# Attention column sums: adding the other rows' exponentials and making the reciprocal diagonal on GpSimd instead of VectorE

## The chip, the cores and the metric

The kernel runs on all 8 cores of one Trainium2 chip, the same program on each core, with no traffic between cores. Core c computes one half (1024 rows) of the output of batch c // 2; for the attention it holds all 2048 rows of its batch, its own half first. The metric is the device time of the slowest core in microseconds (us), the median over runs.

## The reference

```python
xn = _layernorm(x, axis=-1)
# attention, 16 heads of 128, per batch of 2048 rows
w = (xn @ W.T)                       # per head: 2048 x 128
q, k, v = rms_norm(w, g1), rms_norm(w, g2), rms_norm(w, g3)
att = q @ k.T / sqrt(128)            # 2048 x 2048 per head
score = softmax(att, axis=-1) + softmax(att, axis=-2)
s = (score @ v) @ W
# feed-forward with int8 weights, 2048 -> 8192 -> 2048
g = silu(ffn(xn))
return x + s * g
```

x is 4 x 2048 x 2048, float32. q, k and v are one projection with three gains, so with the gains in one operand the matrix of exponentials is symmetric up to the gain; its row sums and its column sums are the same set of numbers, and only one exponential per element of the needed part is taken.

## The kernel before

There are three stages. The first (about 0 to 430 us) normalizes x, turns it with TensorE, projects it and stores the normalized heads in DRAM. The second (430 to 1005 us) is the attention. The third (1005 us to the end) makes the output projection and the feed-forward with a fast scheme for 2 x 2 blocks of products.

The attention runs over h = 0 to 16, one head and one step of delay. In step h TensorE makes the scores of head h and the value products of head h-1. The scores come in NSLOT = 24 slots n (`SLOTS`, L62): a slot is 128 rows (block rb) against 1024 columns, two matmuls of 512 columns into one of two pairs of PSUM banks, and ScalarE takes the exponential of it with a row sum as a by-product (L692). Sixteen slots keep their exponentials in the ring E of NE = 20 tiles (own half of the columns; slots 0, 2, .. 14 for the blocks 8 to 15, called "kept" 0 to 7, and slots 16 to 23 for the blocks 0 to 7); eight slots (1, 3, .. 15) only want the row sum and write to the scratch escr.

The row sums of the own blocks lack the columns of the other half. These are taken as column sums of the kept blocks 8 to 15: seven adds put the first eight kept tiles of a head together in `pre` (L468, L472), and eight narrow matmuls with a vector of ones finish the sum (L281), into PSUM. They stand in TensorE's order behind slot n = 19. Then `totals(h)` (L402 to L420) on VectorE adds the parts (Sc), takes the reciprocal (rS), and makes `diag`, eight 128 x 128 diagonal matrices with the reciprocals on them, as a product of the identity and rS. TensorE multiplies them by ones (L261, behind slot 4 of the next head) so that each column's reciprocal stands in every partition, and VectorE copies that from PSUM to `rbc` (L460). Then each kept tile of the head is scaled in place, E = (rbc + rS) * E (L477, called "es" in the table), 16 a head, and TensorE uses scaled tile k behind slot 8 + k of the next head (L273). GpSimd (POOL) only multiplies the turned keys of the head after the next by the gains (`turned_times_gains`, L855 to L860, into rnTq).

The order on VectorE is written out in the table HEAD_WORK (L67): the adds of head h ("pre", k) are mixed with the scalings of head h-1 ("es", k). Ahead of them stand `totals(h-1)`, `take_y(h-2)` (L424, from PSUM) and the copy to rbc; behind them the sums of the output's halves (`moving_sums_of_y`, and in steps 2 to 6 `moving_sums_of_x`, L449).

Waits that matter: the exponential of kept tile k of head h goes into the ring slot of tile k - 4 of head h-1 and so waits for that one's product (`pv_done`); in TensorE's order the scores of slot n + 1 stand behind the value product of slot n, which waits for its scaled tile (`scaled`).

Of the kernel before, what the change touches and what calls it, by code (L numbers as in the profile page):

```python
# [12 lines left out]
ALU = mybir.AluOpType  # L13
# [3 lines left out]
NH = 16  # L17
# [39 lines left out]
def last_down(t):  # L57
# [5 lines left out]
NSLOT = len(SLOTS)  # L63
KEPT = [rb for rb, own in SLOTS if own]
NE = 20

HEAD_WORK = ([("pre", 1), ("pre", 2), ("pre", 3), ("es", 0), ("es", 1), ("pre", 4), ("es", 2), ("es", 3), ("pre", 5),  # L67
              ("es", 4), ("es", 5), ("pre", 6), ("es", 6), ("es", 7), ("pre", 7)] + [("es", k) for k in range(8, 16)])


def kept_slot(k):

    return SLOTS.index((KEPT[k], True))
# [13 lines left out]
def build():  # L87
# [21 lines left out]
    def sb(name, shape, dtype, off):  # L109
        return nc.alloc_sbuf_tensor_at(name, shape, dtype, offset=base + off)  # L110
# [11 lines left out]
    E = sb("E", [128, NE, 1024], BF16, 112 * KB)  # L122
# [5 lines left out]
    pre = sb("pre", [128, 1024], BF16, 180 * KB)  # L128
    diag = sb("diag", [128, 8, 128], BF16, 188 * KB)
# [19 lines left out]
    rS = [sb(f"rS{i}", [128, 16], F32, sml + 512 + 64 * i) for i in range(2)]  # L149
# [5 lines left out]
    ident = sb("ident", [128, 128], BF16, sml + 1536)  # L155
# [7 lines left out]
    with ExitStack() as ctx:  # L163
        PS = ctx.enter_context(nc.psum_tensor("PS", [128, 4096], F32))
        sem = {n: ctx.enter_context(nc.semaphore(n)) for n in SEMAPHORES}
# [28 lines left out]
        def pe(t):  # L194
# [46 lines left out]
            for h in range(NH + 1):  # L241
                for n in range(NSLOT):
                    if h < NH:
                        rb, own = SLOTS[n]
                        o = 1024 * (n % 2)
                        if n == 0:
                            t.wait_ge(turned_ld[h % 2], 16 * (h // 2 + 1))
                            t.wait_ge(sem["rnTq_set"], h + 1)
                        if NSLOT * h + n >= 2:
                            t.wait_ge(sem["exp_done"], NSLOT * h + n - 1)  # L250
                        for c in range(2):
                            i0 = 512 * c + (0 if own else 1024)
                            mm = t.matmul(PS[:, o + 512 * c:o + 512 * (c + 1)], rnTq[h % 2][:, 128 * rb:128 * (rb + 1)],  # L253
                                          rnT[h % 2][:, 0, i0:i0 + 512], start=True, stop=True)
                        mm.then_inc(sem["att_done"], 1)
                    if h >= 1 and n == 4:
                        t.wait_ge(sem["diag_set"], h)
                        if h >= 2:
                            t.wait_ge(sem["rbc_set"], h - 1)
                        for c in range(2):  # L260
                            mm = t.matmul(PS[:, 3072 + 512 * c:3584 + 512 * c], ones[:, :], diag[:, 4 * c:4 * c + 4, :],  # L261
                                          start=True, stop=True)
                        mm.then_inc(sem["spread_done"], 1)
                    if h >= 1 and 8 <= n:
                        k = n - 8
                        e = 16 * (h - 1) + k
                        if k == 0:
                            t.wait_ge(v_ld[(h - 1) % 2], 16 * ((h - 1) // 2 + 1))
                            if h >= 2:
                                t.wait_ge(sem["y_set"], h - 1)  # L270
                        t.wait_ge(sem["scaled"], e + 1)
                        for c in range(2):
                            mm = t.matmul(PS[:, 2048 + 512 * c:2560 + 512 * c], vh[(h - 1) % 2][:, KEPT[k], :],  # L273
                                          E[:, e % NE, 512 * c:512 * (c + 1)], start=(k == 0), stop=(k == 15))
                        mm.then_inc(sem["pv_done"], 1)
                    if h < NH and n == 19:
                        t.wait_ge(sem["pre_set"], 7 * (h + 1))
                        if h >= 1:
                            t.wait_ge(sem["rbc_set"], h)
                        for c in range(8):  # L280
                            mm = t.matmul(PS[:, 3072 + c:3073 + c], pre[:, 128 * c:128 * (c + 1)], ones[:, 0:1],  # L281
                                          start=True, stop=True)
                        mm.then_inc(sem["cs_done"], 1)
# [69 lines left out]
        def dve(v):  # L353
# [48 lines left out]
            def totals(h):  # L402

                i = h % 2
                v.wait_ge(sem["exp_done"], NSLOT * (h + 1))
                v.wait_ge(sem["cs_done"], h + 1)
                if h >= 1:
                    v.wait_ge(sem["rs_set"], h)
                v.tensor_tensor(Sc[:, 0:8], S1[i][:, 0:8], PS[:, 3072:3080], ALU.add).then_inc(sem["own_set"], 1)
                v.tensor_tensor(Sc[:, 8:16], S1[i][:, 8:16], S2[i][:, 8:16], ALU.add).then_inc(sem["all_set"], 1)  # L410
                v.wait_ge(sem["own_set"], h + 1)
                v.wait_ge(sem["all_set"], h + 1)
                if h >= 2:
                    v.wait_ge(sem["scaled"], 16 * (h - 1))
                v.reciprocal(rS[i][:, :], Sc[:, :]).then_inc(sem["rs_set"], 1)
                v.wait_ge(sem["rs_set"], h + 1)
                if h >= 1:
                    v.wait_ge(sem["spread_done"], h)
                v.tensor_tensor(diag[:, :, :], bass.AP(ident, 0, [[128, 128], [0, 8], [1, 128]]),
                                bass.AP(rS[i], 0, [[16, 128], [1, 8], [0, 128]]), ALU.mult).then_inc(sem["diag_set"], 1)  # L420

            def take_y(h):
                v.wait_ge(sem["pv_done"], 16 * (h + 1))
# [27 lines left out]
            for h in range(NH + 1):  # L451
                if h >= 1:
                    totals(h - 1)
                if h >= 2:
                    take_y(h - 2)
                if h >= 1:
                    v.wait_ge(sem["spread_done"], h)
                    if h >= 2:
                        v.wait_ge(sem["scaled"], 16 * (h - 1))
                    v.tensor_copy(rbc[:, :], PS[:, 3072:4096]).then_inc(sem["rbc_set"], 1)  # L460
                for what, k in HEAD_WORK:
                    if what == "pre" and h < NH:
                        e = 16 * h + k
                        v.wait_ge(sem["exp_done"], NSLOT * h + kept_slot(k) + 1)
                        if k == 1:
                            if h >= 1:
                                v.wait_ge(sem["cs_done"], h)
                            v.tensor_tensor(pre[:, :], E[:, (e - 1) % NE, :], E[:, e % NE, :],  # L468
                                            ALU.add).then_inc(sem["pre_set"], 1)
                        else:  # L470
                            v.wait_ge(sem["pre_set"], 7 * h + k - 1)
                            v.tensor_tensor(pre[:, :], pre[:, :], E[:, e % NE, :], ALU.add).then_inc(sem["pre_set"], 1)  # L472
                    elif what == "es" and h >= 1:
                        e = 16 * (h - 1) + k
                        if k == 0:
                            v.wait_ge(sem["rbc_set"], h)
                        v.scalar_tensor_tensor(E[:, e % NE, :], rbc[:, :], rS[(h - 1) % 2][:, KEPT[k]:KEPT[k] + 1],  # L477
                                               E[:, e % NE, :], ALU.add, ALU.mult).then_inc(sem["scaled"], 1)
                if h >= 2:
                    moving_sums_of_y(h - 2)  # L480
                if 2 <= h <= 6:
                    moving_sums_of_x(h - 2)
# [345 lines left out]
        def pool(g):  # L828
# [26 lines left out]
            def turned_times_gains(h):  # L855
                g.wait_ge(turned_ld[h % 2], 16 * (h // 2 + 1))
                if h >= 2:
                    g.wait_ge(sem["att_done"], NSLOT * (h - 1))
                g.tensor_scalar(rnTq[h % 2][:, :], rnT[h % 2][:, 0, :], gv[:, 2:3], 1.0,  # L859
                                ALU.mult, ALU.mult).then_inc(sem["rnTq_set"], 1)  # L860
# [1 line left out]
            g.wait_ge(sem["gq_set"], 2)  # L862
            turned_times_gains(0)
            for h in range(NH + 1):
                if h == 0:
                    turned_times_gains(1)
                    continue
                if h + 1 < NH:
                    turned_times_gains(h + 1)
            g.wait_ge(sem["pv_done"], 16 * NH)  # L870
            load_weights(1)
            for q, (kind, t4, idx) in enumerate(QUADS):
# [109 lines left out]
```

## Time and profile before

| | before |
|---|---|
| median of 3 runs | 2312.77 us (2310.28 to 2360.32) |
| the profiled execution | 2310.31 us |
| its span, slowest core (core 3) | 2308.8 us |
| spans of the 8 cores | 2297.1 to 2308.8 us |
| core 3, busy: TensorE / VectorE / ScalarE / GpSimd | 1947.1 / 1450.7 / 884.9 / 351.4 us |
| attention, 430 to 1005 us, busy: the same | 391.0 / 484.1 / 442.2 / 37.7 us of 575 |
| granted TensorE clock in the attention, as a share of full speed | 0.89 |

A profile's page names an instruction by line, engine, operation and its tiles, output first. DVE is VectorE, ACT ScalarE, PE TensorE, POOL GpSimd. A busy time includes what an instruction waits for once it has been started, so one that takes longer than its equals was held up inside. All rows further down are of core 3 where no other core is named.

### The profile page before, as it was taken

To read this page: it belongs to the slowest core of one execution; us is meant where nothing else is said; L and a number is where in the kernel's file an instruction comes from. 1 tells how busy PE (TensorE), PEld (TensorE's weight loads), DVE (VectorE), ACT (ScalarE), POOL (GpSimd) and SP (SyncE) were. 2 spreads that over 40 slices of the span, in tenths; PEclk is the share of its full clock that TensorE was granted. 3 is DMA by queue.
4 is the path that set the end of the run, shared out by engine and by line. 5 is a ranking of instruction groups with operands and counts; after the bars stand their busy time and mean duration, and the time that the engine had idled before them with its cause. 6 is when DMAs were issued, how large, how long until landed. Compare 5 with 4: busy or idle time off the path is not lost.

```text
span 2308.8 us, 28295 instructions; the slowest of 8 cores (2297.1 to 2308.8 us)
## 1 busy us (share of the span) xinstructions
PE 1947.1 (84%) x8546; PEld 808.2 (35%) x8546; DVE 1450.7 (63%) x1810; ACT 884.9 (38%) x1442; POOL 351.4 (15%) x324
## 2 busy tenths in 40 slices
PE   1687787666766766689999999999999999999985
PEld 0233333111211211224444444444444444444432
DVE  0122222179988888875676655767667676677777
ACT  2355554578878878701222112121111210112222
POOL 1000000000000001001111111112421124211255
PEclk9788888699989999979999999999999999999998
DMA  9421110211012121036222344223852238522386
GB/s 200 93 73 64 73 64 28 46 28 37 19 37 37 20 36 37 10 64 138 105 79 92 114 178 148 91 92 114 268 165 92 92 105 267 176 92 90 130 277 233
DMA packets 100737, 236.81 MB, mean 103 GB/s; under 512 B 70896, under 2 KB 70896, under 8 KB 77040
## 3 DMA queue, kind: packets, MB, share of 16 engines
q1 hardware_dynamic: 83440, 117.56, 17.5%
q0 software_dynamic: 17152, 117.45, 16.5%
q8 instruction: 75, 1.23, 0.2%
q14 instruction: 70, 0.57, 0.1%
HBM read 146.91 MB, written 46.14 MB: 84 GB/s over the span
## 4 chain that ended last, share of the span: by engine, by line
PE 66%; DVE 11%; ACT 10%; issue 6%; DMA 5%; POOL 1%; ACTq 0%; DVEq 0%; SPq 0%; POOLq 0%
PE PS L325 51%; PE PS L225 11%; DVE E L477 7%; ACT E L692 6%; DMA whT<-wt_in 3%; ACT escr L692 2%; DVE pre L472 2%; PE PS L273 1%; DMA pio<-part_dram 1%; PE PS L253 1%; DVE rmsS L380 1%; ACT PS L642 1%; ACT xnT_t L665 1%; ACT XO L665 0%; DMA raw<-wq_in 0%
## 5 line engine op out<-in xcount | busy, mean ns | idle before, releaser
L325 PE MATMUL PS<-XO,sums 128*128 128x512 bf16 x2560 | 574.1, 379 | 0.0
L325 PEld LDWEIGHTS PS<-XO,sums 128*128 128x128 bf16 x2560 | 250.5, 98 | 302.1
L253 PE MATMUL PS<-rnT,rnTq 128*128 128x512 bf16 x768 | 252.5, 413 | 76.5 <-ACT E L692 42.3
L692 ACT ACTIVATE E<-PS,shift 128x1024 bf16<-128x1024 f32 x256 | 285.0, 1116 | 76.0 <-PE PS L273 43.1
L477 DVE SCALAR_TENSOR_TENSOR E<-rbc,rS,E 128x1024 bf16<-128x1024 bf16 x256 | 312.3, 1277 | 0.1
L325 PE MATMUL PS<-FO,sums 128*128 128x512 bf16 x1280 | 290.5, 381 | 0.9 <-DVE sums L491 0.8
L273 PE MATMUL PS<-E,vh 128*128 128x512 bf16 x512 | 173.6, 424 | 115.3 <-DVE E L477 115.1
L325 PE MATMUL PS<-XO,raw 128*128 128x512 bf16 x1024 | 241.9, 379 | 0.0
L705 ACT COPY ws_k<-PS 128x512 f32<-128x512 f32 x104 | 61.0, 586 | 454.9 <-PE PS L325 454.9
L701 ACT COPY m2k<-PS 128x512 f32<-128x512 f32 x104 | 60.8, 585 | 413.6 <-PE PS L325 413.6
L546 DVE TENSOR_TENSOR u_t<-PS,m2k 128x512 f32<-128x512 f32 x104 | 71.7, 689 | 193.5 <-PE PS L325 176.0
L325 PEld LDWEIGHTS PS<-FO,sums 128*128 128x128 bf16 x1280 | 125.8, 98 | 154.6 <-issue 5.7
L859 POOL TENSOR_SCALAR rnTq<-rnT,gv 128x2048 bf16<-128x2048 bf16 x16 | 37.1, 2317 | 812.3 <-DMA rnT<-w_dram 780.1
L225 PE MATMUL PS<-whT,XO 128*128 128x512 bf16 x512 | 137.1, 436 | 26.2 <-DMA whT<-wt_in 18.8
L692 ACT ACTIVATE escr<-PS,shift 128x1024 bf16<-128x1024 f32 x128 | 143.1, 1118 | 39.9 <-PE PS L253 39.6
L850 POOL DMA_DIRECT2D raw<-wq_in x96 | 54.7, 570 | 625.2 <-DVE sums L491 584.5
L380 DVE TENSOR_REDUCE rmsS<-PS 128x8 f32<-128x1024 f32 x32 | 39.2, 1225 | 165.3 <-ACT PS L642 165.3
L325 PEld LDWEIGHTS PS<-XO,raw 128*128 128x128 bf16 x1024 | 100.2, 98 | 120.8
L253 PEld LDWEIGHTS PS<-rnT,rnTq 128*128 128x128 bf16 x768 | 65.6, 100 | 219.1 <-issue 183.9
L325 PE MATMUL PS<-FO,raw 128*128 128x512 bf16 x512 | 124.0, 384 | 19.3 <-ACT m2k L701 19.3
L225 PE MATMUL PS<-whT,xnT_t 128*128 128x512 bf16 x512 | 130.0, 421 | 7.4 <-ACT xnT_t L665 7.4
L491 DVE TENSOR_TENSOR sums<-raw 128x2048 bf16<-128x2048 bf16 x104 | 129.0, 1240 | 4.6 <-DMA raw<-wq_in 4.2
(106 smaller groups left out, 2054.2 us busy)
## 6 DMA issues: line engine op xcount, KB each, us to landing
raw<-wq_in POOLq DMA_DIRECT2D x96, 1024.0 KB, 5.1
part_dram<-pio SPq DMA_DIRECT2D x24, 1024.0 KB, 6.0
pio<-part_dram SPq DMA_DIRECT2D x24, 1024.0 KB, 9.3
x_t<-x_in SPq DMA_DIRECT2D x16, 1024.0 KB, 5.9
whT<-wt_in POOLq DMA_DIRECT2D x8, 1024.0 KB, 17.5
raw<-ws_in POOLq DMA_DIRECT2D x8, 1024.0 KB, 10.5
w_dram<-rn_t SPq DMA_DIRECT2D x16, 512.0 KB, 2.7
vh<-w_dram SPq DMA_DIRECT2D x16, 512.0 KB, 5.1
```

Source lines behind the costliest of these rows:

```text
L225: mm = t.matmul(PS[:, pofs + 512 * n: pofs + 512 * (n + 1)], lhsT, whT[:, k, 1024 * fh + 512 * n: 1024 * fh + 512 * (n + 1)], start=(k == ...
L253: mm = t.matmul(PS[:, o + 512 * c:o + 512 * (c + 1)], rnTq[h % 2][:, 128 * rb:128 * (rb + 1)], rnT[h % 2][:, 0, i0:i0 + 512], start=True, ...
L273: mm = t.matmul(PS[:, 2048 + 512 * c:2560 + 512 * c], vh[(h - 1) % 2][:, KEPT[k], :], E[:, e % NE, 512 * c:512 * (c + 1)], start=(k == 0), ...
L325: mm = t.matmul(quad_bank(q, b), lhsT, mov[:, MOVING[m], k, :], start=(k == 0 and m in (1, 2, 3, 7)), stop=(k == 7), skip_group_check=(m i ...
L380: v.reduce_sum(rmsS[:, 8 * fh:8 * (fh + 1)], bass.AP(PS, 3072, [[4096, 128], [128, 8], [1, 128]]), axis=AX.X).then_inc(sem["w_red"], 1)
L477: v.scalar_tensor_tensor(E[:, e % NE, :], rbc[:, :], rS[(h - 1) % 2][:, KEPT[k]:KEPT[k] + 1], E[:, e % NE, :], ALU.add, ALU.mult).then_inc ...
L491: v.tensor_tensor(cb[:, 0:2, :], rw[:, 0:3:2, :], bass.AP(rw, 1024, [[4096, 128], [0, 2], [1, 1024]]), ALU.add).then_inc(sem["comb_set"], 1)
L546: v.tensor_tensor(u_t[:, :], quad_bank(q, R_BANK), m2k[:, :], ALU.subtract).then_inc(sem["u_set"], 1)
L692: s.activation(dst, PS[:, o:o + 1024], AF.Exp, bias=shift[:, :], scale=1.0, accum_out=total).then_inc(sem["exp_done"], 1)
L701: s.copy(m2k[:, :], quad_bank(q, S_BANK)).then_inc(sem["m2_kept"], 1)
L705: s.copy(ws_k[:, :], quad_bank(q, S_BANK)).then_inc(sem["ws_kept"], 1)
L850: g.dma_start(out=raw[q % 2][:, :, :], in_=wq_in[q - FIRST_FFN, :, :, :]).then_inc(raw_ld[q % 2], 16)
```

## The change

GpSimd takes over two things from VectorE: the seven adds into pre of each head, and the product that makes diag (for head h-1, ahead of the adds of head h). `turned_times_gains` for the next head moves from the start of a step to a place behind the fourth add. VectorE keeps the totals, the reciprocal, the copy to rbc and the 16 scalings, which now follow each other without anything between. The narrow matmuls of the column sums move from behind slot 19 to behind slot 21.

```diff
-HEAD_WORK = ([("pre", 1), ("pre", 2), ("pre", 3), ("es", 0), ("es", 1), ("pre", 4), ("es", 2), ("es", 3), ("pre", 5),
...
@@ TensorE
-                    if h < NH and n == 19:
+                    if h < NH and n == 21:
                         t.wait_ge(sem["pre_set"], 7 * (h + 1))
@@ VectorE, totals
                 v.reciprocal(rS[i][:, :], Sc[:, :]).then_inc(sem["rs_set"], 1)
                 v.wait_ge(sem["rs_set"], h + 1)
-                if h >= 1:
-                    v.wait_ge(sem["spread_done"], h)
-                v.tensor_tensor(diag[:, :, :], bass.AP(ident, 0, [[128, 128], [0, 8], [1, 128]]),
-                                bass.AP(rS[i], 0, [[16, 128], [1, 8], [0, 128]]), ALU.mult).then_inc(sem["diag_set"], 1)
@@ VectorE, steps
-                for what, k in HEAD_WORK:
-                    if what == "pre" and h < NH:
...
-                            v.tensor_tensor(pre[:, :], pre[:, :], E[:, e % NE, :], ALU.add).then_inc(sem["pre_set"], 1)
-                    elif what == "es" and h >= 1:
+                for k in range(16):
+                    if h >= 1:
@@ GpSimd
             for h in range(NH + 1):
-                if h == 0:
-                    turned_times_gains(1)
+                if h >= 1:
+                    i = (h - 1) % 2
+                    g.wait_ge(sem["rs_set"], h)
+                    if h >= 2:
+                        g.wait_ge(sem["spread_done"], h - 1)
+                    g.tensor_tensor(diag[:, :, :], bass.AP(ident, 0, [[128, 128], [0, 8], [1, 128]]),
+                                    bass.AP(rS[i], 0, [[16, 128], [1, 8], [0, 128]]),
+                                    ALU.mult).then_inc(sem["diag_set"], 1)
+                if h == NH:
                     continue
-                if h + 1 < NH:
-                    turned_times_gains(h + 1)
+                for k in range(1, 8):
+                    e = 16 * h + k
+                    g.wait_ge(sem["exp_done"], NSLOT * h + kept_slot(k) + 1)
+                    if k == 1:
+                        if h >= 1:
+                            g.wait_ge(sem["cs_done"], h)
+                        g.tensor_tensor(pre[:, :], E[:, (e - 1) % NE, :], E[:, e % NE, :],
+                                        ALU.add).then_inc(sem["pre_set"], 1)
+                    else:
+                        g.wait_ge(sem["pre_set"], 7 * h + k - 1)
+                        g.tensor_tensor(pre[:, :], pre[:, :], E[:, e % NE, :], ALU.add).then_inc(sem["pre_set"], 1)
+                    if k == 4 and h + 1 < NH:
+                        turned_times_gains(h + 1)
```

On VectorE, a step of the attention before (from the reciprocal of a head on; the number behind a name is that of the buffer):

```order
L415 RECIPROCAL rS_105<-Sc 128x16
L419 TENSOR_TENSOR diag<-ident,rS_105 128x1024
L424 TENSOR_SCALAR YO<-PS,gv 128x2x512
L460 CAST rbc<-PS 128x1024
L468 TENSOR_TENSOR pre<-E 128x1024
L472 TENSOR_TENSOR pre<-pre,E 128x1024 x2
L477 SCALAR_TENSOR_TENSOR E<-rbc,rS_105,E 128x1024 x2
L472 TENSOR_TENSOR pre<-pre,E 128x1024
L477 SCALAR_TENSOR_TENSOR E<-rbc,rS_105,E 128x1024 x2
```

The same place with the change (L459 is the scaling that was L477):

```order
L412 RECIPROCAL rS_105<-Sc 128x16
L417 TENSOR_SCALAR YO<-PS,gv 128x2x512
L453 CAST rbc<-PS 128x1024
L459 SCALAR_TENSOR_TENSOR E<-rbc,rS_105,E 128x1024 x16
L426 TENSOR_TENSOR YO<-YO 128x512
```

The product of diag and all adds are gone from this queue, and the sixteen scalings stand in one piece.

On GpSimd, from the first weights' load into the attention, before:

```order
L848 DMA raw_70<-ws_in 128x4096
L859 TENSOR_SCALAR rnTq_61<-rnT_59,gv 128x2048
L859 TENSOR_SCALAR rnTq_62<-rnT_60,gv 128x2048
L859 TENSOR_SCALAR rnTq_61<-rnT_59,gv 128x2048
L859 TENSOR_SCALAR rnTq_62<-rnT_60,gv 128x2048
```

The same place with the change (L841 is the gains' product, L863 and L867 the adds, L852 diag):

```order
L830 DMA raw_70<-ws_in 128x4096
L841 TENSOR_SCALAR rnTq_61<-rnT_59,gv 128x2048
L863 TENSOR_TENSOR pre<-E 128x1024
L867 TENSOR_TENSOR pre<-pre,E 128x1024 x3
L841 TENSOR_SCALAR rnTq_62<-rnT_60,gv 128x2048
L867 TENSOR_TENSOR pre<-pre,E 128x1024 x3
L852 TENSOR_TENSOR diag<-ident,rS_105 128x1024
L863 TENSOR_TENSOR pre<-E 128x1024
```

Each head now puts eight TENSOR_TENSOR instructions of 1024 columns into this queue beside the one product of gains, which stands behind the fourth add.

## Rows read from the trace of the kernel before

**Rows 1.** Windows, one head of the attention: busy us and instructions of each engine
```profile
607.00:641.00 34.00, 22.60 (x91) 6.77 (x90) 31.11 (x32) 27.44 (x49) 2.17 (x2) 0.95 0.15 31
```

**Rows 2.** Single lines: durations ns min/median/max, first and last start us
```profile
L409 DVE TENSOR_TENSOR Sc<-S,PS x16: 150/163/165, 462.5 to 978.1; 128x8 f32<-128x8 f32 x16
L472 DVE TENSOR_TENSOR pre<-pre,E x96: 679/692/2405, 439.5 to 966.3; 128x1024 bf16<-128x1024 bf16 x96
```

**Rows 3.** Timeline, VectorE, one step: start us, us, instruction [idle before <-releaser]
```profile
598.84 2.28 DVE L449 TENSOR_TENSOR XO<-XO 128x4096 bf16<-128x4096 bf16 x1
...
601.87 1.23 DVE L419 TENSOR_TENSOR diag<-ident,rS 128x1024 bf16<-128x1024 bf16 x1 [0.17 <-DVE rS L415]
...
604.64 1.23 DVE L460 CAST rbc<-PS 128x1024 bf16<-128x1024 f32 x1 [0.35 <-PE PS L261]
...
607.85 1.78 DVE L472 TENSOR_TENSOR pre<-pre,E 128x1024 bf16<-128x1024 bf16 x1 [0.59 <-ACT E L692]
609.56 2.47 DVE L477 SCALAR_TENSOR_TENSOR E<-rbc,rS,E 128x1024 bf16<-128x1024 bf16 x2
...
623.20 9.65 DVE L477 SCALAR_TENSOR_TENSOR E<-rbc,rS,E 128x1024 bf16<-128x1024 bf16 x8
```

**Rows 4.** Timeline, ScalarE, the same step
```profile
599.91 1.11 ACT L692 ACTIVATE E<-PS,shift 128x1024 bf16<-128x1024 f32 x1
...
607.54 1.14 ACT L692 ACTIVATE escr<-PS,shift 128x1024 bf16<-128x1024 f32 x1
...
612.08 1.11 ACT L692 ACTIVATE E<-PS,shift 128x1024 bf16<-128x1024 f32 x1 [3.31 <-PE PS L273]
...
634.16 1.11 ACT L692 ACTIVATE E<-PS,shift 128x1024 bf16<-128x1024 f32 x1
```

**Rows 5.** Timeline, TensorE, the same step
```profile
603.87 0.59 PE L261 MATMUL PS<-diag,ones 128*128 128x512 bf16 x2
...
610.98 1.01 PE L273 MATMUL PS<-E,vh 128*128 128x512 bf16 x2 [2.56 <-DVE E L477]
...
613.49 0.68 PE L253 MATMUL PS<-rnT,rnTq 128*128 128x512 bf16 x2
...
628.64 0.34 PE L281 MATMUL PS<-ones,pre 128*128 128x1 bf16 x8
```

**Rows 6.** Timeline, GpSimd, the same step
```profile
606.62 2.48 POOL L859 TENSOR_SCALAR rnTq<-rnT,gv 128x2048 bf16<-128x2048 bf16 x1 [31.63 <-DMA rnT<-w_dram]
```

**Rows 7.** Timeline of core 4, GpSimd and VectorE, a later head
```profile
917.35 2.13 POOL L859 TENSOR_SCALAR rnTq<-rnT,gv 128x2048 bf16<-128x2048 bf16 x1 [34.08 <-DMA rnT<-w_dram]
...
917.55 4.19 DVE L477 SCALAR_TENSOR_TENSOR E<-rbc,rS,E 128x1024 bf16<-128x1024 bf16 x2
```

**Rows 8.** Timeline of the feed-forward, GpSimd first, then VectorE
```profile
1597.59 1.26 POOL L887 TENSOR_TENSOR u_t<-u_t,pio 128x512 f32<-128x512 f32 x1 [6.87 <-DVE u_t L546]
1598.82 2.24 POOL L891 TENSOR_TENSOR vp_t<-v_t,pio 128x512 f32<-128x512 f32 x1
...
1604.16 1.26 POOL L902 TENSOR_TENSOR vw_t<-vp_t,w_t 128x512 f32<-128x512 f32 x1 [1.86 <-DVE w_t L569]
...
1598.22 1.72 DVE L491 TENSOR_TENSOR sums<-raw 128x2048 bf16<-128x2048 bf16 x1
1599.86 1.75 DVE L493 TENSOR_TENSOR sums<-raw 128x1024 bf16<-128x1024 bf16 x1
...
1604.47 0.67 DVE L599 TENSOR_TENSOR pio<-PS,u_t 128x512 f32<-128x512 f32 x1
```

**Rows 9.** Single lines on GpSimd and VectorE: durations ns min/median/max
```profile
L859 POOL TENSOR_SCALAR rnTq<-rnT,gv x16: 1966/2208/3840, 430.0 to 918.6; 128x2048 bf16<-128x2048 bf16 x16
L879 POOL TENSOR_TENSOR pio<-pio,sin x28: 1142/1146/1156, 2186.8 to 2286.2; 128x512 f32<-128x512 f32 x28
L491 DVE TENSOR_TENSOR sums<-raw x104: 1211/1215/2195, 1005.8 to 2275.1; 128x2048 bf16<-128x2048 bf16 x104
L493 DVE TENSOR_TENSOR sums<-raw x104: 676/683/1761, 1007.0 to 2276.3; 128x1024 bf16<-128x1024 bf16 x104
```

More of the change, by code:

```diff
@@ L65 @@
 NE = 20
-HEAD_WORK = ([("pre", 1), ("pre", 2), ("pre", 3), ("es", 0), ("es", 1), ("pre", 4), ("es", 2), ("es", 3), ("pre", 5),
-              ("es", 4), ("es", 5), ("pre", 6), ("es", 6), ("es", 7), ("pre", 7)] + [("es", k) for k in range(8, 16)])
 def kept_slot(k):
@@ L460, in dve @@
                     v.tensor_copy(rbc[:, :], PS[:, 3072:4096]).then_inc(sem["rbc_set"], 1)
-                for what, k in HEAD_WORK:
-                    if what == "pre" and h < NH:
[L463 to L471, printed above, removed]
-                            v.tensor_tensor(pre[:, :], pre[:, :], E[:, e % NE, :], ALU.add).then_inc(sem["pre_set"], 1)
-                    elif what == "es" and h >= 1:
+                for k in range(16):
+                    if h >= 1:
                         e = 16 * (h - 1) + k
```

## The prediction

> **What bounds the kernel now.** I read the page first (the attention is a quarter of the span), then the table of windows for one head, then the timelines of the three engines over one step, and last the places where GpSimd and VectorE are busy at the same time. In a head of the attention VectorE is busy for 31.1 of 34 us, ScalarE for 27.4, TensorE for 22.6, GpSimd for 2.2 [rows 1]. The totals of a head start at 462.5 us for the first and at 978.1 for the last of 16, so a head takes 515.6 / 15 = 34.4 us [rows 2].
>
> The step from 599.91 to 634.16 shows where they go. ScalarE takes slots 0 to 7 at (607.54 - 599.91) / 7 = 1.09 us each; slot 8 starts only at 612.08, held for 3.31 us by a value product [rows 4]. That product started at 610.98, the moment after the first scaled tile [rows 5], and VectorE began to scale at 609.56, though rbc was there at 604.64 + 1.23 = 605.87: in between lie three adds and their wait for exponentials [rows 3]. From there on VectorE sets the pace: two scalings and an add by turns, then eight scalings in 9.65 us, 1.20 each, ending at 632.85; the last exponential follows and the next head's slot 0 starts at 634.16, 1.31 us behind the last scaling [rows 3, 4]. So the attention is bound by VectorE's chain rS, diag, rbc, 16 scalings, with the adds mixed in.
>
> **What the change removes.** Seven adds a head, 0.69 us each by their median [rows 2], and diag, 1.23 us [rows 3]. If nothing else happened, the scalings would run from 605.87 for 16 x 1.20 = 19.1 us to 625.0, the head would end at 626.3, 7.9 us earlier than 634.16; ScalarE's own bound is 24 x 1.09 = 26.2 us, just the same. That is the gain that the change has in sight. It is off the path only if GpSimd can work beside VectorE.
>
> **What it adds: work on something the two engines share.** The trace shows what happens when GpSimd reads SBUF while VectorE runs an instruction with two SBUF tensors as inputs. In the step above the gains' product started at 606.62 and took 2.48 us to 609.10; it takes 1.97 when alone [rows 6, 9]. The add at 607.85, 0.69 by its median, took 1.78 and ended at 609.63, half a microsecond after GpSimd had finished [rows 3]. On core 4 the product ran from 917.35 to 919.48, and two scalings started at 917.55 ended at 921.74: 4.19 us where a pair takes 2.47, and after GpSimd's end just 2.26 us were left, the whole of the pair's own work [rows 7, 3]. In the feed-forward it goes to and fro: u_t 1597.59 to 1598.85 on GpSimd; the sums of VectorE, 1.21 alone, end at 1599.94; vp_t, 1.26 its kind alone, ends at 1601.06 after 2.24; the next sums, 0.68 alone, end at 1601.61 [rows 8, 9]. The four take 4.02 us, their own times add up to 4.41. One waits until the other is finished, in both directions, and a change of hands saves about 0.13 us of an instruction's own start. An instruction of VectorE with one input in PSUM is not held: 0.67 us in the middle of vw_t [rows 8]. The scaling has two SBUF inputs (rbc and E), and so has every add now on GpSimd. So the work does not leave the path; it stays on it at GpSimd's price.
>
> The Trainium skill, SBUF — State Buffer, section "Who interferes with whom", says the same of the pair of ports that the two engines share: a VectorE instruction with two SBUF inputs and a GpSimd one that reads SBUF exclude each other for the whole instruction, whatever the amount of data. By that rule alone every microsecond of GpSimd's adds beside the scalings is added to the head, as in the sum below; a reading in which they run side by side would give the 7.9 us of gain instead.
>
> **The price of an add on GpSimd** of 128 x 1024 bf16 does not stand in the trace. From below: the one-input product of 2048 bf16 columns takes 1.97 us alone, half of that is 1.0. From above: two of the 512-column float32 sums at 1.26, 2.5 us [rows 8, 9]. The nearest row is a two-input product of 512 columns with one input in bf16, 1.15 us [rows 9]; two of these less one start of 0.13 are 2.15, and I take that. The Trainium skill, GPSIMD Engine Reference, section "Elementwise — side-by-side cycle accounting", gives 4497 ns for a two-input add of 2048 float32 columns; half of it, 2.25 (an estimate from that page), would make the sum below 9 us longer.
>
> **The sum for one head.** diag: GpSimd starts it at about 601.8 and ends at 604.0, where VectorE ended at 603.10. TensorE's product of it stood behind slot 4 and started at 603.87 [rows 5], so it comes some 0.1 to 0.3 us later than before, which I leave at nothing for a head without a delay ahead of its totals. The copy to rbc reads PSUM and isn't held; it still ends at 605.9. Until then GpSimd has made add 1 (its exponentials, slots 0 and 2, are there). From 605.9 the two take turns without a gap: one of them always has work, VectorE with its scalings, GpSimd with adds 2 to 7 and the gains' product. That is 16 x 1.20 = 19.1, plus 1.97, plus 6 x 2.15 = 12.9, less 2 x 0.13 for each of seven turns = 1.8: 32.2 us, so the last scaling ends at 638.1 where it ended at 632.85. 5.2 us a head more, for 15 heads 78 us.
>
> The other parts. In five steps a sum over x (2.28 us, to 601.12) holds the totals back by 1.1 us behind ScalarE's end at 599.91 [rows 3, 4]; before, slot 4 hid this; now a diag that is 0.9 us longer shows, and add 1 ends later: 0.7 us x 5 = 3.5. The last step has no exponentials and no adds, and diag lies bare on its path: 2.15 - 1.23 = 0.9, say 1. TensorE's clock: after 2.56 us of idle time a pair took 1.01 us where others take 0.59, and the three pairs from 610.98 to 613.49 came 0.84 us apart, so a slot of two pairs takes 1.67 us (the lower of its two levels, 1.2 GHz); the one at 613.49 took 0.68 and was faster again [rows 5]. Slots that are 2 to 3.5 us apart leave such gaps in each turn; that is hidden while VectorE is waited for, but at the start of the last eight scalings a slot of 1.67 meets a pace of 1.20 for two or three slots. 0 to 1 us a head, I take 0.5: 7 us. Head 0 has adds and no scalings: its second add started at 439.5 [rows 2], so from about 437 seven of them and the gains' product are 7 x 2.15 + 2 = 17 us, done at 455 or so, and slot 21 comes about three slots before the totals of 462.5, at 459: nothing. The move to slot 21 itself costs nothing while add 7 ends well before the last scaling. The feed-forward is not touched. Sum: 78 + 3.5 + 1 + 7 = 90 us on this execution's 2310.3, which stands 2.5 us under the median: 2400 us.
>
> **The rivals.** (1) The exclusion as above: 2350 to 2450 over its unknowns. An add of 2.5 us gives 6 x 0.35 x 15 = 32 more; turns that save nothing 27 more; an add of 1.6 gives 50 less. 0.66. (2) An add in bf16 is so fast that it comes out even. The head is as long as before when an add takes 2.15 - 5.2 / 6 = 1.3 us; the lower bound of 1.0 gives 6 x 1.15 = 6.9 less, -1.7 a head, 2310 - 26 + 12 = 2296. Between 1.0 and 1.6 the time is 2296 to 2350, within 2% of before (about what a measurement can tell here). For it speaks only the one-input row; against it that every two-input row on GpSimd takes 1.15 us or more for half the columns. 0.16. (3) Faster: the exclusion doesn't hold for the scalings and these adds, since they differ in form from what the rows show. Then scalings and exponentials give 26.4 us a head, but GpSimd's chain of 17 us from 604 ends at about 623, a microsecond behind slot 21, so 27.5: 6.9 x 15 = 103 us less, 2207. It decides if a scaling keeps 1.28 us while an add runs beside it. Against it is core 4's pair [rows 7]. 0.08. (4) GpSimd gets the worse of the turns, VectorE going twice or more for each add, and add 7 comes so late that the column sums at slot 21 hold the end. From the sums at 628.64 behind slot 19 to the next head's 634.16 were 5.5 us [rows 5, 4]; two slots later 3.1 are left, against 1.3 behind the last scaling. If both end together the head is 1.8 us longer still, 27 in all: 2427, and up to 2450 with a clock that stays low. It decides when fewer than two scalings are left behind add 7. 0.10.
>
> **The numbers.** Slower by over 2% is (4) and nearly all of (1): 0.76. Within 2%: (2), 0.16. Faster: (3), 0.08. The range from 2345 to 2445 leaves out (3), most of (2) and the top end of (1) and (4), about 0.25 with (2)'s upper edge taken in.
>
> **What would show it.** In the profile after: scalings that took 1.28 us should show durations of 3 us and more wherever an add is under way, about seven to nine of 16 a head, and adds on GpSimd of 2.15 us alone and up to 4.6 held; VectorE's busy time in the attention should rise though it has fewer instructions, and the totals should be 39.5 to 41 us apart instead of 34.4. The exponential of slot 8 should start earlier than before (about 611, the first scaling no longer behind three adds) and the following ones later. The column sums should not be waited for. If scalings stay at 1.28 us beside adds, (3) is true and the time falls; if adds take 1.0 to 1.5, it is (2); if TensorE idles at the column sums until the last add, (4).

## The result, and the profile after

| | before | changed |
|---|---|---|
| undisturbed executions | 2310.3 and 2312.8 us | 2389.9, 2390.5 and, beside the four of the next row, 2398.3 us |
| median of all runs | 2336.55 us (4) | 2416.03 us (4) |
| ratio of undisturbed runs | | 1.0352, 95% interval 1.0302 to 1.0402 |
| span of the slowest core in the profile | 2308.8 us | 2388.4 us |

The change makes the kernel 3.5% slower. The medians also hold executions in which the cores of one die ran at a lower clock; all comparisons here are of undisturbed ones. Lines of the changed kernel have moved: L406 is the first sum of the totals, L459 the scaling, L863 and L867 the adds, L852 diag, L841 the gains' product, L453 the copy to rbc, L270 the value product.

The page of the changed kernel (core 7), engines' busy time, and the groups of the scaling and of the adds from its fifth part (busy us, mean ns | idle before):

```profile
PE 1995.1 (84%) x8546; PEld 817.1 (34%) x8546; DVE 1531.6 (64%) x1682; ACT 887.0 (37%) x1442; POOL 668.9 (28%) x452
L459 DVE SCALAR_TENSOR_TENSOR E<-rbc,rS,E 128x1024 bf16<-128x1024 bf16 x256 | 496.4, 2011 | 1.7
L867 POOL TENSOR_TENSOR pre<-pre,E 128x1024 bf16<-128x1024 bf16 x96 | 247.7, 2580 | 68.4 <-ACT E L674 63.8
```

VectorE has 128 instructions fewer than before (1682 against 1810) and is busy for 81 us more: its scalings take 2011 ns in the mean where they took 1277.

Single lines of the changed kernel (durations ns min/median/max, first and last start us):

```profile
L406 DVE TENSOR_TENSOR Sc<-S,PS x16: 148/162/164, 461.2 to 1054.8; 128x8 f32<-128x8 f32 x16
L459 DVE SCALAR_TENSOR_TENSOR E<-rbc,rS,E x256: 1270/1274/3141, 468.0 to 1078.2; 128x1024 bf16<-128x1024 bf16 x128
L863 POOL TENSOR_TENSOR pre<-E x16: 2110/2118/2124, 435.1 to 1018.4; 128x1024 bf16<-128x1024 bf16 x16
L867 POOL TENSOR_TENSOR pre<-pre,E x96: 2114/2662/3189, 437.7 to 1040.0; 128x1024 bf16<-128x1024 bf16 x96
L852 POOL TENSOR_TENSOR diag<-ident,rS x16: 1894/1895/1896, 461.9 to 1055.6; 128x1024 bf16<-128x1024 bf16 x16
L841 POOL TENSOR_SCALAR rnTq<-rnT,gv x16: 1967/2937/2943, 428.1 to 989.5; 128x2048 bf16<-128x2048 bf16 x16
```

The totals are (1054.8 - 461.2) / 15 = 39.57 us apart, against 34.37 before [rows 2]: 5.2 us a head, 78 us in 15 heads, of a difference of 79.6 between the spans. Add 1 of each head, made while VectorE works from PSUM, always takes 2.11 us; adds 2 to 7 take 2.66 in the median and up to 3.19, since they wait inside for a scaling. A scaling that GpSimd is ahead of takes up to 3.14 instead of 1.27.

Timeline of the changed kernel, GpSimd and then VectorE, one step (start us, us, instruction):

```profile
819.27 1.89 POOL L852 TENSOR_TENSOR diag<-ident,rS 128x1024 bf16<-128x1024 bf16 x1 [11.99 <-DVE rS L412]
821.65 2.12 POOL L863 TENSOR_TENSOR pre<-E 128x1024 bf16<-128x1024 bf16 x1 [0.49 <-ACT E L674]
823.92 5.17 POOL L867 TENSOR_TENSOR pre<-pre,E 128x1024 bf16<-128x1024 bf16 x2
829.36 2.79 POOL L867 TENSOR_TENSOR pre<-pre,E 128x1024 bf16<-128x1024 bf16 x1 [0.27 <-ACT E L674]
832.13 2.94 POOL L841 TENSOR_SCALAR rnTq<-rnT,gv 128x2048 bf16<-128x2048 bf16 x1
835.04 3.08 POOL L867 TENSOR_TENSOR pre<-pre,E 128x1024 bf16<-128x1024 bf16 x1
839.71 2.66 POOL L867 TENSOR_TENSOR pre<-pre,E 128x1024 bf16<-128x1024 bf16 x1 [1.60 <-ACT E L674]
844.47 2.15 POOL L867 TENSOR_TENSOR pre<-pre,E 128x1024 bf16<-128x1024 bf16 x1 [2.10 <-ACT E L674]
...
822.79 1.22 DVE L453 CAST rbc<-PS 128x1024 bf16<-128x1024 f32 x1 [2.27 <-PE PS L258]
824.12 31.96 DVE L459 SCALAR_TENSOR_TENSOR E<-rbc,rS,E 128x1024 bf16<-128x1024 bf16 x16
857.75 0.16 DVE L406 TENSOR_TENSOR Sc<-S,PS 128x8 f32<-128x8 f32 x1 [0.33 <-ACT E L674]
```

This is the whole case. The sixteen scalings now stand in one piece, and the piece takes 31.96 us instead of 19.2. In it lie six adds and the gains' product, seven instructions that read SBUF, and the trace has seven long scalings in it: 2.98 to 3.14 us each, the other nine 1.27. The first scaling may start at 824.12, and so it does, but it has to let add 2 (823.92) finish. The last add ends at 846.6, 9.5 us before the last scaling at 856.08. So the adds do not come late: as long as GpSimd has one ready the two engines take turns, and only where it waits for an exponential (the idle times of 1.60 and 2.10 us) does VectorE make a second scaling in between. Over the whole attention 104 scalings of 256 took 2.5 us or more, seven in each of 14 steps and six in the last step with adds, which has no gains' product; all others took under 1.3.

What the exponentials see (timeline of the changed kernel, ScalarE and TensorE, the step that begins at 619.36):

```profile
629.49 1.11 ACT L674 ACTIVATE E<-PS,shift 128x1024 bf16<-128x1024 f32 x1 [1.26 <-PE PS L270]
...
636.94 1.11 ACT L674 ACTIVATE escr<-PS,shift 128x1024 bf16<-128x1024 f32 x1 [2.69 <-PE PS L250]
...
634.92 1.01 PE L270 MATMUL PS<-E,vh 128*128 128x512 bf16 x2 [2.04 <-DVE E L459]
```

Slot 8 comes 10.1 us after slot 0, two us sooner than the 12.2 of before [rows 4], since the first scaling no longer stands behind three adds. From slot 10 on ScalarE waits for scores that stand behind value products that wait for scalings. The gain at the head of the step is real and is spent behind it. TensorE waits for scalings for 155.8 us in all, 115.1 before.

### The profile page after: what moved, and what is told of

It is laid out like the page before. It is cut to its first block, busy times and chain, and to the rows that moved or that the text cites. A ratio compares the mean times of both kernels' runs of the same rounds, so it can differ in the third digit from the quotient of the medians.

```text
span 2388.4 us, 28311 instructions; the slowest of 8 cores (2380.1 to 2388.4 us)
## 1 busy us (share of the span) xinstructions
PE 1995.1 (84%) x8546; PEld 817.1 (34%) x8546; DVE 1531.6 (64%) x1682; ACT 887.0 (37%) x1442; POOL 668.9 (28%) x452
## 3 DMA queue, kind: packets, MB, share of 16 engines
q8 instruction: 75, 1.23, 0.2%
## 4 chain that ended last, share of the span: by engine, by line
PE 63%; DVE 19%; ACT 6%; issue 5%; DMA 5%; POOL 1%; ACTq 0%; SPq 0%; DVEq 0%; POOLq 0%
PE PS L322 50%; DVE E L459 16%; PE PS L222 11%; ACT E L674 3%; DMA whT<-wt_in 3%; PE PS L250 1%; DMA pio<-part_dram 1%; ACT escr L674 1%; DVE rbc L453 1%; DVE rmsS L377 1%; ACT PS L624 1%; PE PS L270 1%; ACT xnT_t L647 1%; ACT XO L647 0%; DMA raw<-wq_in 0%
## 5 line engine op out<-in xcount | busy, mean ns | idle before, releaser
L459 DVE SCALAR_TENSOR_TENSOR E<-rbc,rS,E 128x1024 bf16<-128x1024 bf16 x256 | 496.4, 2011 | 1.7
L250 PE MATMUL PS<-rnT,rnTq 128*128 128x512 bf16 x768 | 276.1, 447 | 71.8 <-ACT E L674 38.8
L270 PE MATMUL PS<-E,vh 128*128 128x512 bf16 x512 | 194.0, 468 | 155.8 <-DVE E L459 155.8
L322 PE MATMUL PS<-FO,sums 128*128 128x512 bf16 x1280 | 296.1, 386 | 1.5 <-DVE sums L473 1.4
L867 POOL TENSOR_TENSOR pre<-pre,E 128x1024 bf16<-128x1024 bf16 x96 | 247.7, 2580 | 68.4 <-ACT E L674 63.8
L250 PEld LDWEIGHTS PS<-rnT,rnTq 128*128 128x128 bf16 x768 | 71.9, 108 | 230.4 <-issue 201.7
L902 POOL TENSOR_TENSOR vw_t<-v_t,w_t 128x512 f32<-128x512 f32 x80 | 101.1, 1264 | 158.2 <-DVE w_t L551 158.2
L841 POOL TENSOR_SCALAR rnTq<-rnT,gv 128x2048 bf16<-128x2048 bf16 x16 | 45.1, 2818 | 354.7 <-DMA rnT<-w_dram 354.7
L270 PEld LDWEIGHTS PS<-E,vh 128*128 128x128 bf16 x512 | 38.6, 103 | 301.5 <-issue 298.1
```

The costliest lines, as they stand in the source:

```text
L322: mm = t.matmul(quad_bank(q, b), lhsT, mov[:, MOVING[m], k, :], start=(k == 0 and m in (1, 2, 3, 7)), stop=(k == 7), skip_group_check=(m i ...
L867: g.tensor_tensor(pre[:, :], pre[:, :], E[:, e % NE, :], ALU.add).then_inc(sem["pre_set"], 1)
L902: g.tensor_tensor(vw_t[:, :], first[:, :], w_t[:, :], ALU.add).then_inc(sem["vw_set"], 1)
```

## The experiments

All were run beside the kernel before, on the same chip for each group; the changed kernel was not run again beside them, so 2390 us is its time from above, and the kernel before differs by under 0.2% between the groups. In every one the attention's time follows from the 15 distances between totals.

**Half adds.** Adds 2 to 7 on half the columns:

```diff
-g.tensor_tensor(pre[:, :], pre[:, :], E[:, e % NE, :], ALU.add)
+g.tensor_tensor(pre[:, 0:512], pre[:, 0:512], E[:, e % NE, 0:512], ALU.add)
```

> The changed kernel with adds 2 to 7 of each head done on the first 512 of 1024 columns only (the column sums of the other four blocks are left incomplete, so the reciprocals of these rows are off). Exclusion theory: in the changed kernel an add takes 2.11 us alone and a head 39.6 us; a half add takes about 1.1 us, six of them take 6.0 us off the shared time of a head, 90 us in all: 2390 - 90 = 2300 us, about the kernel before. Rival (the sixteen scalings in one piece are slow for another reason, such as TensorE's lower clock or the order of the queues, whatever GpSimd is doing): within 20 us of 2390.

Measured: 2300.3 us (2299.3 to 2302.0), ratio to before 0.995 (0.9932 to 0.9968). The lines of this run:

```profile
L406 DVE TENSOR_TENSOR Sc<-S,PS x16: 150/164/164, 464.1 to 967.8; 128x8 f32<-128x8 f32 x16
L867 POOL TENSOR_TENSOR pre<-pre,E x96: 1148/1922/2148, 440.9 to 954.7; 128x512 bf16<-128x512 bf16 x96
```

A half add takes 1.15 us alone, 0.97 less than a whole one; six are 5.8 us, and the head went from 39.57 to (967.8 - 464.1) / 15 = 33.58, 6.0 us less. VectorE's instructions are the same in both kernels. The time of a scaling piece goes with GpSimd's, one for one. The run also places the point of no change: at 1.15 us an add the kernel is some 13 us (0.5%) faster than before, and 90 adds share them, so it lies about 0.15 us above that, at the 1.3 of the prediction.

**Fills for adds.** The same length of work on GpSimd that reads nothing:

```diff
-g.tensor_tensor(pre[:, :], pre[:, :], E[:, e % NE, :], ALU.add).then_inc(sem["pre_set"], 1)
+g.memset(fill[:, :], 0.0).then_inc(sem["pre_set"], 1)     # fill: 2304 columns, bf16
```

> The changed kernel with adds 2 to 7 of each head replaced by fills of a spare tile of 2304 bf16 columns with zeros, with the same waits and signals (the column sums lack six tiles). A fill should take 2.0 to 2.4 us like an add, but reads nothing. Theory (it is the reading of SBUF on both engines that excludes): the scalings go on at 1.28 us beside the fills, only add 1, diag and the gains' product are left against them, and a head takes about 28 us: 2390 - 11.6 x 15 = 2216 us. Rival A (the length of GpSimd's chain of nine instructions is what the head waits for): no change, 2390 within 15 us. Rival B (any use of SBUF by GpSimd holds VectorE): the same 2390, with scalings of over 3 us beside fills.

Measured: 2220.7 us, ratio 0.9605 (0.9584 to 0.9626). Its lines (L460 is the scaling, L407 the totals, L842 the gains' product):

```profile
L407 DVE TENSOR_TENSOR Sc<-S,PS x16: 147/162/164, 462.3 to 887.1; 128x8 f32<-128x8 f32 x16
L460 DVE SCALAR_TENSOR_TENSOR E<-rbc,rS,E x256: 1270/1276/2916, 468.1 to 910.6; 128x1024 bf16<-128x1024 bf16 x128
L868 POOL MEMSET fill<- x96: 2012/2017/2018, 440.2 to 876.9; 128x2304 bf16 x96
L842 POOL TENSOR_SCALAR rnTq<-rnT,gv x16: 1968/3845/4196, 430.6 to 843.0; 128x2048 bf16<-128x2048 bf16 x16
```

All 96 fills took 2.01 to 2.02 us and the scalings 1.28 in the median, the mean of all being 1.37; a head took (887.1 - 462.3) / 15 = 28.3 us. GpSimd's chain was as long as with adds less a tenth of a microsecond each, so its length is not what a head waits for, and writing to SBUF from GpSimd does not hold VectorE. The gains' product, the one instruction left in that stretch that reads, waited for scalings (3.85 us in the median against 1.97 alone) and held one. The Trainium skill, SBUF — State Buffer, section "Who interferes with whom", has this line drawn: an instruction with two SBUF inputs contends with a GpSimd one that reads SBUF, not with one that only writes it; the fills' trace agrees (2.02 us at most).

**Scaling from PSUM.** The other side of the pair: the adds stay, the scaling gets one SBUF input.

```diff
-v.scalar_tensor_tensor(E[:, e % NE, :], rbc[:, :], rS[(h - 1) % 2][:, KEPT[k]:KEPT[k] + 1],
+v.scalar_tensor_tensor(E[:, e % NE, :], PS[:, 3072:4096], rS[(h - 1) % 2][:, KEPT[k]:KEPT[k] + 1],
                        E[:, e % NE, :], ALU.add, ALU.mult)
...
-                    if h < NH and n == 21:
+                    if h < NH and n == 23:
```

> The changed kernel, but the scalings read the spread reciprocals where TensorE put them in PSUM instead of the copy rbc in SBUF, so each has one SBUF input; the copy is still made, all adds stay on GpSimd, and the column sums move behind slot 23, since their 8 columns lie in the same banks. Theory (two SBUF inputs are what makes a scaling exclude GpSimd): no scaling is held, all 16 take about 1.28 us, the adds 2.11, and the head is bound by ScalarE at 26.2 us plus a little: 27 us, 2390 - 12.6 x 15 = 2201 us. Rival A (length of GpSimd's chain): 2390 within 15. Rival C (the scaling from PSUM in float32 is itself slower, 2 us or more): 35 us a head or more, 2320 or above.

Measured: 2201.1 us, a single value, so without an interval. Its lines:

```profile
L459 DVE SCALAR_TENSOR_TENSOR E<-PS,rS,E x256: 1272/1274/1285, 468.2 to 889.3; 128x1024 bf16<-128x1024 f32 x128
L867 POOL TENSOR_TENSOR pre<-pre,E x96: 2115/2122/2137, 438.6 to 856.0; 128x1024 bf16<-128x1024 bf16 x96
```

Not one of 256 scalings took over 1.29 us, and not one of the adds over 2.14. The instructions and their number are those of the changed kernel. What differs is the place and type of one operand (float32 in PSUM for bf16 in SBUF), the place of the column sums, for which nothing waits in the changed kernel (below), and that TensorE waits for the scalings before it writes into these banks again, where it waited for the copy. 2390 - 2201 = 189 us are gone. This shows the cause from VectorE's side as the fills show it from GpSimd's.

**The same without the copy.** The copy to rbc is dropped, and the waits on it become waits on the scalings.

> As the one before, without the copy to rbc, which nothing reads any more. Theory: the first scaling may start 1.2 us earlier, but ScalarE's 24 exponentials are the bound by then, so 0 to 1 us a head is left of that: 2190 to 2201 us. Rival (VectorE's chain still bounds): 18 us below the run with the copy.

Measured: 2194.8 us (2194.3 to 2195.3), ratio 0.9492 (0.9475 to 0.9509): 5.1% faster than the kernel before, 118 us. The line of its totals:

```profile
L406 DVE TENSOR_TENSOR Sc<-S,PS x16: 163/164/165, 462.5 to 862.4; 128x8 f32<-128x8 f32 x16
```

And VectorE's timeline over one of its steps (L454 is the scaling):

```profile
626.66 19.16 DVE L454 SCALAR_TENSOR_TENSOR E<-PS,rS,E 128x1024 bf16<-128x1024 f32 x16 [2.20 <-PE PS L258]
...
649.21 0.16 DVE L406 TENSOR_TENSOR Sc<-S,PS 128x8 f32<-128x8 f32 x1 [3.05 <-ACT E L669]
```

A head takes (862.4 - 462.5) / 15 = 26.66 us. The 16 scalings take 19.16 in one piece, and VectorE then waits 3 us for ScalarE, whose 24 exponentials of 1.09 are the bound now. Against the single value of the run with the copy this kernel is 6 us faster, 0.4 a head.

**The column sums' place.** `n == 21` set back to `n == 19` in the changed kernel.

> The changed kernel with the column sums back behind slot 19. In its profile add 7 of a head ends at 648.2 us and the column sums behind slot 21 are issued at 656.5, with slot 19 at about 654.4. Theory (the sums wait for nothing at either place): no change, 2390 within 6 us. Rival (GpSimd's adds came late and the move of two slots hid it): 1 to 2 us a head longer, 2405 to 2420.

Measured: 2392.0 us (2390.8 and 2393.1), the same as the changed kernel. The move of two slots did nothing. The place behind slot 23 was not tried by itself; it comes after the last scaling and cannot make the sums earlier, so it explains no gain of the runs from PSUM.

**Only diag on GpSimd.** The kernel before with that one edit.

> The kernel before with only the diagonal of reciprocals made on GpSimd; the adds stay on VectorE and the column sums behind slot 19. Theory: diag takes 1.90 us instead of 1.23, and TensorE's product of it stands behind slot 4, which is due about then, so 0 to 0.3 us a head: the time before plus 0 to 6 us. Rival (diag's way over GpSimd is what the change costs): tens of us above before, up to 80.

Measured: 2316.7 us, a single value; the kernel before took 2312.8 to 2318.3 beside it. An effect of up to 6 us can't be told from none here; the tens of microseconds of the rival are excluded.

**The kernel before, scaling from PSUM.** Adds and diag stay on VectorE.

> The kernel before (adds and diag on VectorE) with the scalings reading the reciprocals from PSUM, no copy to rbc, and the column sums behind slot 23. Theory (the gain of the version with adds on GpSimd comes from VectorE having the 16 scalings alone, with the copy a small part): in the kernel before the first scaling waits behind three adds and their exponentials, not for the copy, so 0 to 1 us a head: 2295 to 2312 us. Rival (most of the gain lies in the scaling from PSUM itself or in the missing copy): 2195 to 2250.

Measured: 2307.3 us, ratio 0.996 (0.9947 to 0.9974). The scaling from PSUM alone gives 0.4%. The gain of 5.1% needs both parts: the adds off VectorE, and a scaling that does not exclude them.

## Why the prediction was right, point by point

The sum gave 2400 us against 2310.3 for the profiled execution, a ratio of 1.039; measured were 1.035 and, for the profiled execution after, 2389.9.

Five of the points rest on steps of VectorE. Single rows of its timeline in the kernel before (those in between are left out, here and in the next two groups): the totals (L409) of two steps in a row, twice, a copy to rbc, the last eight scalings of a step, and the last totals and the first sums of the third stage (L491):

```profile
601.04 0.15 DVE L409 TENSOR_TENSOR Sc<-S,PS 128x8 f32<-128x8 f32 x1
635.30 0.15 DVE L409 TENSOR_TENSOR Sc<-S,PS 128x8 f32<-128x8 f32 x1
807.40 0.17 DVE L409 TENSOR_TENSOR Sc<-S,PS 128x8 f32<-128x8 f32 x1 [0.23 <-ACT E L692]
811.89 1.22 DVE L460 CAST rbc<-PS 128x1024 bf16<-128x1024 f32 x1 [1.23 <-PE PS L261]
830.11 9.65 DVE L477 SCALAR_TENSOR_TENSOR E<-rbc,rS,E 128x1024 bf16<-128x1024 bf16 x8
841.33 0.16 DVE L409 TENSOR_TENSOR Sc<-S,PS 128x8 f32<-128x8 f32 x1 [0.23 <-ACT E L692]
978.15 0.16 DVE L409 TENSOR_TENSOR Sc<-S,PS 128x8 f32<-128x8 f32 x1 [0.23 <-ACT E L692]
1005.85 1.22 DVE L491 TENSOR_TENSOR sums<-raw 128x2048 bf16<-128x2048 bf16 x1
```

The same in the changed kernel (totals L406, copy L453, sums L473), with the last eight scalings of the last step that has scores:

```profile
620.49 0.15 DVE L406 TENSOR_TENSOR Sc<-S,PS 128x8 f32<-128x8 f32 x1
624.26 1.23 DVE L453 CAST rbc<-PS 128x1024 bf16<-128x1024 f32 x1 [1.66 <-PE PS L258]
660.14 0.16 DVE L406 TENSOR_TENSOR Sc<-S,PS 128x8 f32<-128x8 f32 x1
818.40 0.16 DVE L406 TENSOR_TENSOR Sc<-S,PS 128x8 f32<-128x8 f32 x1 [1.34 <-ACT E L674]
1037.76 13.37 DVE L459 SCALAR_TENSOR_TENSOR E<-rbc,rS,E 128x1024 bf16<-128x1024 bf16 x8
1054.77 0.16 DVE L406 TENSOR_TENSOR Sc<-S,PS 128x8 f32<-128x8 f32 x1 [2.31 <-ACT E L674]
1083.52 1.22 DVE L473 TENSOR_TENSOR sums<-raw 128x2048 bf16<-128x2048 bf16 x1
```

The steps from 601.04 and from 620.49 hold a sum over x, those from 807.40 and 818.40 none. And TensorE in the changed kernel's last step with scores (L270 is the value product, L250 the scores):

```profile
1044.10 1.01 PE L270 MATMUL PS<-E,vh 128*128 128x512 bf16 x2 [2.04 <-DVE E L459]
1047.46 1.06 PE L270 MATMUL PS<-E,vh 128*128 128x512 bf16 x2
1049.17 1.01 PE L270 MATMUL PS<-E,vh 128*128 128x512 bf16 x2
1050.01 0.60 PE L250 MATMUL PS<-rnT,rnTq 128*128 128x512 bf16 x2
```

- **Exclusion in turns.** Held, and by size in the step shown. From the end of the copy to the last scaling the sum had 32.2 us; the step shown ran from 824.01 to 856.08, 32.1. The change of hands held too: an add of 2.12 us stretches a scaling by 3.14 - 1.27 = 1.87, so 0.25 is saved, two times the 0.13 of the sum. Half adds, fills and the scaling from PSUM each took away one part of the cause and moved the time by what that part was priced at.
- **The price of an add.** 2.15 us from the nearest row; 2.12 measured. Had the bounds' lower end (1.0) been true, the kernel would have come out even, as the half adds at 1.15 show. The page's figure, 4497 ns for 2048 float32 columns by the GPSIMD Engine Reference of the Trainium skill, section "Elementwise — side-by-side cycle accounting", halves to 2.25; the trace has 2.12 for bf16, so it was a little high here.
- **diag.** 2.15 was the price of an add; its row shows 1.90. It lay behind slot 4, as said: from the totals to the end of the copy the step from 807.40 took 5.71 us and the one from 818.40 took 5.62. In the last step, with nothing to cover it, the way from the totals to the start of the third stage's sums grew from 27.70 us (978.15 to 1005.85) to 28.75 (1054.77 to 1083.52): 1.05, where 1 was written down.
- **The sum over x.** The mechanism was right and its size was not. The longer diag does show where a sum over x holds back the totals: from the totals to the end of the copy the step from 601.04 took 4.83 us (605.87 by rows 3), the one from 620.49 took 624.26 + 1.23 - 620.49 = 5.00. But that is 0.17 us, not 0.7. In the five steps of the changed kernel it was 0.17 four times and 0.79 once, 1.4 us in all, where 3.5 was written down.
- **TensorE's clock.** The granted share over the attention went from 0.89 to 0.79, and pairs at the lower level stand behind waits of 2.04 us (the row at 634.92). Whether that costs something shows in the time from the last scaling to the totals, which wait for ScalarE's last exponential. In the step shown it is 857.75 - 856.08 = 1.67 us, before it was 841.33 - 839.76 = 1.57: there the slow pairs are over before the last seven scalings begin. In the last step with scores it is 1054.77 - 1051.13 = 3.6: a wait of 2.04 us is followed by pairs of 1.01 to 1.06 us up to the one at 1049.17, so slots 1.7 us apart stand against scalings 1.20 apart, which is what the prediction described. In all 15 steps of the two traces this time adds up to 32.0 us against 28.0. So the term is 4 us at most, half of it in one step, where the sum took 7. That the clock made the other half too was not shown.
- **Multiplying one step by 15.** 5.2 us a head came out (78.0 in all), but not from the exclusion alone. The stretches from the copy's end to the last scaling add up to 478.7 us after and 406.4 before, 72.3 more, not 78. The last step with adds has no gains' product in it, since no head follows for which to make it, and took 30.3 instead of 32.1; the first took 31.6; and before, the mean was 27.1 where the step from 601.04 had 27.0. The rest of the 78.0 are the 4.0 of the term above and 1.6 between totals and the end of the copy, most of it the term on the sum over x. That the exclusion's term alone equals the measured growth is thus partly luck; the whole sum, with 88.5 for these three terms, was 10.5 us too high.
- **Turns.** Seven to nine scalings of 16 were expected to be held, and seven are, one for each add from 2 to 7 and one for the gains' product. Adds of up to 4.6 us were expected and no add took over 3.19: none waited for two scalings, each for less than one.
- **The rivals.** An even result by fast adds was refuted by 2.12 us, a gain by scalings that run beside adds by the 3.14 us, and adds that come late by the 9.5 us between the last add and the last scaling and by the run with slot 19.

## What to carry to other kernels

Work moved from VectorE to GpSimd is only off the path if the two don't exclude each other: look in the trace for instructions of VectorE with two SBUF inputs that take longer than their equals while GpSimd is busy, and price the move as an exchange of VectorE's duration (0.7 us here) for GpSimd's (2.1 us), not as a removal. If one of the two inputs already lies in PSUM, try reading it there: here that freed both engines, and the same move of work made the kernel 3.5% slower with the scalings reading the copy in SBUF and 5.1% faster with the scalings reading PSUM. Half the amount of the moved work is a good experiment, since it gives the slope and the point of no change in one run.

## What the runs showed of the hardware that was not expected

- GpSimd's fills of 2304 bf16 columns, 2.01 us each, left scalings with two SBUF inputs at 1.28 us, where adds of the same length stretched them to 3.14.
- The scaling took 1.274 us with its first input in float32 from PSUM and 1.274 with it in bf16 from SBUF.
- An add of 512 bf16 columns on GpSimd took 1.15 us and one of 1024 took 2.11; the product with two repeated operands (diag) of 1024 took 1.90.
- Between back-to-back scalings an add of GpSimd got its turn after less than one scaling (3.19 us at most, 2.12 alone), but the gains' product between fills waited 1.9 us, longer than one (3.85 in the median, 1.97 alone). What decides whose turn it is was not tried.
